# Destinations along the free axis: spread from the transposed local ones by identity columns, and no second load

## The edit

The second load of the destinations and its table in DRAM go, with the three VectorE instructions that made the table. Instead ScalarE copies `LT`, the transposed local destinations (one row for each column and head), once more, as bf16. For each 512 edges TensorE multiplies with a column of the identity, broadcast to 125 columns, which puts one row of `LTb` on all 125 partitions, 128 edges a matmul, 4 matmuls. The values are local to the tile, so one bias (minus the partition's number) does for all units, and one ScalarE instruction of 512 columns does what two of 256 did. VectorE's scan, which writes over `LT`, now waits for the second copy.

```diff
@@ -107,7 +107,6 @@
 
 
         pack_d = nc.dram_tensor("edge_pack", [EPAD, 2], I32).ap()
-        dst_d = nc.dram_tensor("edge_dst", [2, EPAD], BF16).ap()
         ubase_d = nc.dram_tensor("unit_base", [KU * P], F32).ap()
         q_d = nc.dram_tensor("edge_q", [EPAD], F32).ap()
         unit_d = nc.dram_tensor("unit_table", [KU * P, 2], I32).ap()
@@ -125,8 +124,7 @@
         unit_i = sb("unit_i", [1, KU * P], I32)
         ubase = sb("ubase", [P, KU * P])
         unit_j = sb("unit_j", [1, KU * P], I32)
-        unode = sb("unode", [P, KU * P])
-        ones_bf = sb("ones_bf", [2, TN], BF16)
+        minus_n = sb("minus_n", [P, 1])
         eps_ln = sb("eps_ln", [P, 1])
         eps_bn = sb("eps_bn", [P, 1])
         ad = [sb(f"ad{l}", [TN, NT * HEADS[l]]) for l in (0, 1)]
@@ -181,9 +179,6 @@
                 dstz = sb("dstz", [EP, EC], F32, sc)
                 pack_t = sb("pack_t", [EP, EC, 2], I32, sc)
                 pad_pack = sb("pad_pack", [P, C, 2], I32, sc)
-                pad_hl = sb("pad_hl", [P, 2, C], BF16, sc)
-                lo_i = sb("lo_i", [EP, EC], I32, sc)
-                hl = sb("hl", [EP, 2, EC], BF16, sc)
                 base = sb("base", [P, NT], F32, sc)
                 ub = sb("ub", [P, KU], F32, sc)
                 pad_q = sb("pad_q", [P, C], F32, sc)
@@ -299,15 +293,14 @@
                         sp.wait_ge(S("pack_made"), 1)
                         for c in CUTS:
                             sp.dma_start(pack_d[0:E, :].rearrange("(p c) k -> p c k", p=EP)[c], pack_t[c, :, :]).then_inc(S("pack_out"), 16)
-                            sp.dma_start(dst_d[:, 0:E].rearrange("k (p c) -> p k c", p=EP)[c], hl[c, :, :]).then_inc(S("pack_out"), 16)
                         sp.wait_ge(S("unit_out"), 32)
                         sp.dma_start(ubase[:, :], ubase_d.rearrange("(o u) -> o u", o=1).broadcast_to([P, KU * P])).then_inc(S("ubase_in"), 16)
                         sp.dma_start(unit_j[:, :], unit_d.rearrange("(o u) t -> o u t", o=1)[:, :, 1], allow_slow_non_contiguous=True).then_inc(S("unit_in"), 16)
                         sp.dma_start(unit_i[:, :], unit_d.rearrange("(o u) t -> o u t", o=1)[:, :, 0], allow_slow_non_contiguous=True).then_inc(S("unit_in"), 16)
                         for i in range(NG - 5, NG + 2):
                             slot(i, i % 4, i // 4)
-                        sp.wait_ge(S("pad_out"), 80)
-                        sp.wait_ge(S("pack_out"), 2 * ND)
+                        sp.wait_ge(S("pad_out"), 64)
+                        sp.wait_ge(S("pack_out"), ND)
                         sp.wait_ge(S("unit_in"), 32)
                     else:
                         run(sp, slot)
@@ -603,11 +593,7 @@
                         if l == 0 and isinstance(i, int) and i == 3:
                             v.wait_ge(S("src_in"), ND)
                             nc.vector.tensor_copy(pack_t[:, :, 0], src_t[:, :])
-                            nc.vector.tensor_copy(pack_t[:, :, 1].bitcast(F32), dst_t[:, :])
-                            nc.vector.tensor_scalar(lo_i[:, :], dst_t[:, :], P - 1, None, ALU.bitwise_and).then_inc(S("lo"), 1)
-                            v.wait_ge(S("lo"), 1)
-                            nc.vector.tensor_copy(hl[:, 1, :], lo_i[:, :])
-                            nc.vector.tensor_tensor(hl[:, 0, :], dst_t[:, :], lo_i[:, :], ALU.subtract).then_inc(S("pack_made"), 1)
+                            nc.vector.tensor_copy(pack_t[:, :, 1].bitcast(F32), dst_t[:, :]).then_inc(S("pack_made"), 1)
                     run(v, slot)
                     if l == 1:
                         v.wait_ge(S("bn_std"), 1)
@@ -623,7 +609,7 @@
                             nc.vector.tensor_tensor(bi_c[:, q, :, :], bi_c[:, q, :, :], etab[:, :, o + 2, :], ALU.add)
                     if l == 0:
                         v.wait_ge(S("ubase_in"), 16)
-                        nc.vector.tensor_scalar(unode[:, :], ubase[:, :], nid[:, 0:1], -1.0, ALU.add, ALU.mult)
+                        nc.vector.tensor_scalar(minus_n[:, :], nid[:, 0:1], -1.0, None, ALU.mult)
                         nc.vector.memset(fresh[:, 0:1], 1.0)
                         step(nc.vector.tensor_tensor(fresh[:, 1:KU * P], ubase[:, 1:KU * P], ubase[:, 0:KU * P - 1], ALU.not_equal))
                         nc.vector.tensor_scalar(fresh[:, :], fresh[:, :], -0.5, 2.0 * BIG, ALU.add, ALU.mult)
@@ -643,7 +629,8 @@
             own = [u for u in range(U) if u not in FUSED[l]]
             NA = len(own)
             pack = sb(p + "pack", [P, RING, Q, 2], I32, sc)
-            drow = sb(p + "drow", [2, U, UE], BF16, sc)
+            LTb = sb(p + "LTb", [QH, P], BF16, sc)
+            pick_row = sb(p + "pick_row", [QH, QH], BF16, sc)
             if l == 1:
                 qe = sb(p + "qe", [P, RING, Q], F32, sc)
                 b = sb(p + "b", [P, RING, Q, H], F32, sc)
@@ -726,10 +713,10 @@
             with nc.Block() as block:
                 @block.sync
                 def _(sp):
-                    regs = [[sp.alloc_register(f"{p}start{k}_{u}") for u in range(U)] for k in range(2)]
+                    regs = [sp.alloc_register(f"{p}start{u}") for u in range(U)]
 
                     def slot(i, r, t):
-                        if not has(i, 0) and not has(i, 1):
+                        if not has(i, 0):
                             return
                         if late(i, RING):
                             after(sp, p + f"rows_in{r}", filled(t, r, RING, 16 * Q))
@@ -739,27 +726,17 @@
                         if l == 1 and late(i, RING):
                             after(sp, p + "b", i - (RING - 1))
                             held(sp, p + "slot_seen")
-                        if has(i, 0):
-                            sp.reg_load(regs[0], unit_i[0:1, bass.ds(i * U, U)])
+                        sp.reg_load(regs, unit_i[0:1, bass.ds(i * U, U)])
+                        for u in range(U):
+                            s = sp.snap(regs[u], min_val=0, max_val=E)
+                            landed = S(p + f"first_pack{u}") if i == 0 else S(p + f"pack_in{r}")
+                            sp.dma_start(pack[:, r, u * C:(u + 1) * C, :],
+                                         pack_d[bass.ds(s, UE), :].rearrange("(p c) k -> p c k", p=P)).then_inc(landed, 16)
+                        if l == 1:
                             for u in range(U):
-                                s = sp.snap(regs[0][u], min_val=0, max_val=E)
-                                landed = S(p + f"first_pack{u}") if i == 0 else S(p + f"pack_in{r}")
-                                sp.dma_start(pack[:, r, u * C:(u + 1) * C, :],
-                                             pack_d[bass.ds(s, UE), :].rearrange("(p c) k -> p c k", p=P)).then_inc(landed, 16)
-                            if l == 1:
-                                for u in range(U):
-                                    s = sp.snap(regs[0][u], min_val=0, max_val=E)
-                                    sp.dma_start(qe[:, r, u * C:(u + 1) * C],
-                                                 q_d[bass.ds(s, UE)].rearrange("(p c) -> p c", p=P)).then_inc(S(p + f"q_in{r}"), 16)
-                        if has(i, 1):
-                            sp.reg_load(regs[1], unit_i[0:1, bass.ds(i * U - U, U)])
-                            for u in range(U):
-                                s = sp.snap(regs[1][u], min_val=0, max_val=E)
-                                v_ = u // 2
-                                if u % 2 == 0 and late(i, 2):
-                                    after(sp, p + "spread", i * V - 2 * V + (v_ + 1))
-                                    held(sp, p + "spread_seen")
-                                sp.dma_start(drow[:, u, :], dst_d[:, bass.ds(s, UE)]).then_inc(S(p + f"drow_in{(r - 1) % RING}"), 16)
+                                s = sp.snap(regs[u], min_val=0, max_val=E)
+                                sp.dma_start(qe[:, r, u * C:(u + 1) * C],
+                                             q_d[bass.ds(s, UE)].rearrange("(p c) -> p c", p=P)).then_inc(S(p + f"q_in{r}"), 16)
                     run(sp, slot)
 
                 @block.gpsimd
@@ -793,11 +770,16 @@
                             if not one:
                                 return
                             if v_ == 0:
-                                pe.wait_ge(S(p + f"drow_in{r1}"), filled(t, r, 1, 16 * U))
+                                pe.wait_ge(S(p + "LTb"), i)
+                            if isinstance(i, int) and i == 1 and v_ == 0:
+                                pe.wait_ge(S(p + "pick_row"), 1)
                             if v_ >= 2 or late(i, 2):
                                 after(pe, p + "mt_abs", i * V - V + (v_ - 1))
-                            nc.tensor.matmul(bank[2 + v_ % 2][0:TN, :], ones_bf[:, :], drow[:, 2 * v_:2 * v_ + 2, :].rearrange("k u e -> k (u e)"),
-                                             start=True, stop=True).then_inc(S(p + "spread"), 1)
```

(22 more changed lines are left out.)

## What the kernel has to compute

```python
# L0: N = 6250 nodes, 256 wide, 100000 edges and 6250 loops, 4 heads of 64
h = (x @ W).reshape(N, HEADS, HEAD_DIM)
e = a_src[src] + a_dst[dst]
e = jax.nn.leaky_relu(e, NEG_SLOPE)
m = jax.ops.segment_max(e, dst, num_segments=N)
e = jnp.exp(e - m[dst])
denom = jax.ops.segment_sum(e, dst, num_segments=N)
alpha = e / denom[dst]
msg = alpha[:, :, None] * h[src]
out = jax.ops.segment_sum(msg, dst, num_segments=N)
...
x = x + _L0_gnn_ref(_layernorm(x, axis=-1), edge_index, ...)
x = x + _L0_ffn_ref(_layernorm(x, axis=-1)[None], ...)[0]
x = x + _L1_gnn_ref(_layernorm(x, axis=-1), edge_attr_64, ..., src, dst)
x = x + _L1_ffn_ref(_layernorm(x, axis=-1)[None], ...)[0]
```

## The kernel as it stood

| what | value |
|---|---|
| median of 3 runs | 4344.1 us |
| the profiled execution's own time | 4370.65 us |
| its span | 4368.8 us |
| busy over the span | PE 75%, PE weight load 57%, VectorE (DVE) 67%, ScalarE (ACT) 36%, GpSimd (POOL) 48% |
| 400 to 800 us (first attention), of 400 us | PE 272.9, DVE 360.7, ACT 153.3, POOL 305.8 us with 310 gathers |
| 800 to 1200 us (first attention) | PE 282.2, DVE 353.6, ACT 149.3, POOL 307.3 us with 305 gathers |
| 2200 to 2600 us (second attention) | PE 263.8, DVE 237.7, ACT 142.1, POOL 304.8 us with 313 gathers |
| spread matmuls of the second load, 2200 to 3000 us | 156 of 400 ns, their weight loads 130 ns |
| placing, ScalarE | 928 of 125x256 at 464 ns, 464 of 125x512 at 723 ns |

### One profiled run, no edit

How to read it: one execution, slowest core, us unless ns; L and a number is a source line. 1 busy time by engine, 2 the same in 40 slices (tenths; PEclk the granted TensorE clock), 3 DMA queues, 4 the chain that set the end, 5 groups by cost and what they waited for, 6 DMA issues and landing times. The chain is left out here.

```text
span 4368.8 us, 73734 instructions
## 1 busy us (share of the span) xinstructions
PE 3282.1 (75%) x15898; PEld 2469.4 (57%) x15898; DVE 2921.5 (67%) x9594; ACT 1557.5 (36%) x4357; POOL 2098.1 (48%) x2122
## 2 busy tenths in 40 slices
PE   6477666677666789964566666666658999999999
PEld 4244444444444578853344444444437888888888
DVE  5598889888887866755556556556557765454554
ACT  3233333333332214432333333333333333333433
POOL 3777777777771024446777777777750000000000
PEclk9577777776776569987677777777779999999999
DMA  5344444444454137744444444444462000000000
GB/s 145 99 105 104 105 106 106 102 105 104 105 100 88 44 94 191 191 126 122 107 106 106 106 105 106 105 105 106 106 76 72 8 6 7 5 7 7 5 7 8
DMA packets 379249, 372.18 MB, mean 85 GB/s; under 512 B 246016, under 2 KB 305580, under 8 KB 378634
## 3 DMA queue, kind: packets, MB, share of 16 engines
q0 software_dynamic: 99072, 273.04, 25.3%
q1 hardware_dynamic: 277994, 94.55, 9.9%
q10 hardware_dynamic: 1818, 0.74, 0.1%
HBM read 326.48 MB, written 41.60 MB: 84 GB/s over the span
## 5 line engine op out<-in xcount | busy, mean ns | idle before, releaser
L781 POOL DMA_INDIRECT g_G<-rows,g_pack x1856 | 1830.0, 986 | 604.7 <-issue 476.9
L814 PE MATMUL bank<-g_G,g_MB 128*125 128x260 f32 x1856 | 679.6, 514 | 180.6 <-DVE acc L1020 179.4
L1020 DVE SCALAR_TENSOR_TENSOR acc<-acc,g_c,bank 125x65 f32 (+1 forms) x2320 | 618.0, 315 | 147.8 <-PE bank L814 72.2
L814 PE MATMUL bank<-g_G,g_M 128*125 128x257 f32 x1856 | 632.3, 488 | 20.7 <-DVE acc L1020 20.5
L814 PEld LDWEIGHTS bank<-g_G,g_MB 128*125 128x125 f32 x1856 | 433.0, 251 | 332.6 <-DVE acc L1020 212.6
L1318 ACT ACTIVATE e_h<-bank,bn_shift,bn_scale 128x250 f32<-128x250 f32 x800 | 401.3, 556 | 532.7 <-PE bank L1271 412.5
L885 ACT ACTIVATE g_mt_d<-bank,unode 125x256 bf16<-125x256 f32 x928 | 384.6, 464 | 507.9 <-PE bank L799 507.6
L814 PEld LDWEIGHTS bank<-g_G,g_M 128*125 128x125 f32 x1856 | 417.4, 241 | 147.3 <-DVE acc L1020 26.5
L1442 DVE SCALAR_TENSOR_TENSOR X<-bank,e_cw,X 125x256 f32 (+1 forms) x400 | 175.1, 479 | 408.4 <-PE bank L1280 406.2
L1280 PE MATMUL bank<-e_w,e_h 128*125 128x256 f32 x1400 | 334.2, 382 | 20.7 <-ACT e_h L1318 16.6
L919 ACT COPY g_LT<-bank 64x128 f32<-64x128 f32 (+1 forms) x116 | 29.8, 257 | 870.0 <-PE bank L829 862.3
(11 more groups left out here) (325 smaller groups left out, 4542.7 us busy)
## 6 DMA issues: line engine op xcount, KB each, us to landing
g_G<-rows,g_pack POOLq DMA_INDIRECT x1856
acc<-in_edge_attr SPq DMA_DIRECT2D x50, 476.0 KB
g_pack<-edge_pack SPq DMA_DIRECT2D x928, 2.0 KB
g_drow<-edge_dst SPq DMA_DIRECT2D x928, 1.0 KB
expert_out<-x_y SPq DMA_DIRECT2D x54, 256.0 KB
g_qe<-edge_q SPq DMA_DIRECT2D x464, 1.0 KB
rows<-acc SPq DMA_DIRECT2D x25, 227.5 KB
rows<-n_T SPq DMA_DIRECT2D x25, 224.9 KB
```

Of the source, the lines that this page charges most:

```text
L781: nc.gpsimd.indirect_dma_start(G[:, r, q, :], None, rows_d[l], bass.IndirectOffsetOnAxis(ap=pack[:, r, q, 0:1], axis=0)).then_inc(S(p + f" ...
L814: mm_ = nc.tensor.matmul(sum_bank(r, k, u)[0:TN, 0:HW], left, G[:, rk, q, :], start=(c == 0), stop=(c == C - 1))
L1020: ins = nc.vector.scalar_tensor_tensor(at, at, c1[:, rk, u, h:h + 1], sum_bank(r, k, u)[0:TN, h * W:(h + 1) * W], ALU.mult, ALU.add)
```

## A guess before measuring

GpSimd's row gathers were taken to pace both attention stages, leaving slots unchanged. First-stage savings of 2 us, plus 0.5 to 1 us for bias setup, were taken as 3 us off 4344: 4341 us, range 4330 to 4351.

## Measured

The kernel needs nearly the same time, 0.38% less.

The kernel after takes 4327.9 us, median of 7 runs (4325.1 to 4333.4), against 4344.1 us before on the same chip (7 runs, 4340.6 to 4346.9). The ratio is 0.9962, 95% interval 0.9951 to 0.9973: 16 us less, about 12 to 21. The forecast was 4341 us, 3 us less, in a range of 4330 to 4351.

The account below looks back on a forecast made before the run.

Parts of the forecast that it names:

- the slots keep their length: Both attention stages: slots stay at 20.5 to 20.9 us, since the change touches nothing on GpSimd.
- The additions: Each attention slot: one more small ScalarE copy and more small matmuls, under 1 us, fit into PE's wait of about 2 us.
- the strongest way to a longer time: First attention: small matmuls over 2.5 us dearer, or VectorE's scan held by the second copy; slots 0.6 us over GpSimd's, 4376 us.
- In both attention stages GpSimd sets the pace: Both attentions: 16 gathers a slot at 1.25 us each give 20.1 us, against slots of 20.5 to 20.9 us.
- I count 2 us for these, at most 4, and 0.5 to 1 us for the smaller bias setup: First stage: removed VectorE table instructions and 0.4 MB store save 2 us, at most 4; smaller bias setup 0.5 to 1.
- some tenths: End of each attention: the three slots that drain it can move by some tenths of a us.

## Review

### Why the prediction was wrong, and where it was right

**The main cause.** The change gained 16 us (ratio 0.9962) where 3 us were forecast, and little of it came from the work that it saves in the attentions. Two parts make up most, 11 us: the destination table that is no longer made and stored in the first stage, 6.1 us (with the table put back alone the first gather came at 117.2 us, without it at 111.1 us), and 5 us in a loop of the sort, whose code is the same: its stretch takes 188.2 us before and 182.8 us after. With 32 idle semaphore increments added to VectorE's stream ahead of it, the kernel before does the same stretch in 183.6 us, and the whole in 0.9984 of its time (0.9976 to 0.9993). The change moved that loop to a better place in the instruction stream.

**That the slots keep their length: right.** A slot (the work on eight units, 58 in an attention) of the first attention takes 20.43 us in a typical trace of the kernel before and 20.46 us after, one of the second 20.49 and 20.47 us. The additions (a bf16 copy on ScalarE, 16 small matmuls for four wide ones) fit in: in a slot of the trace after the copy ends at 914.50 us, and VectorE's scan, which waits for it, begins at 917.02 us. With two placings of 256 columns instead of one of 512 the slots stayed too, at 20.41 and 20.48 us. TensorE did not become the limit, which was named as the strongest way to a longer time (4376 us).

**"In both attention stages GpSimd sets the pace": half wrong.** It had hardly a wait of over 0.3 us in either, but that does not make it the pacer. Its gathers, 0.95 us each, stretch: in the first attention one that starts while VectorE compares two SBUF operands for the incidence matrix ends only 0.96 us after that instruction. With one operand moved to PSUM the kernel before took 4317.1 us instead of 4348.6 us; the second attention went to 20.00 us a slot, the first stayed at 20.34 us, with GpSimd waiting 42 times. So something else paces the first, VectorE by its busy time there (365.1 of 400 us), though no run shortened its chain to show it. That the slots were forecast right all the same was luck as far as the first attention goes: the change shortened neither engine's chain. By the Trainium skill (SBUF — State Buffer, "Who interferes with whom") this is a shared read interface; the run without the second SBUF input agrees, with 0.6 us of stretch left in the first attention, where the second trace of the kernel before has 24.2 us.

**"I count 2 us for these, at most 4, and 0.5 to 1 us for the smaller bias setup": the mis-sized term, the first stage.** "These" are the instructions that make the destination table and its store. The instructions were worth 2.1 us, as read. The stores were taken for a small addition, but SyncE issues them ahead of the last loads of `X`: VectorE waited 4.7 us for `X` with them and 2.7 us without. The bias setup gave nothing that shows: with the table alone put back the first gather came at 117.2 us, against 117.1 us before. All of it is 6.1 us in these traces, where 2.5 to 3 were put, and none of that is the bias. In four other traces of kernels that make the table the first gather came at 119.1 to 119.7 us.

**The missing terms.** The sum had none for the stages that the change does not touch, where 5 us came from the sorting loop's place in the instruction stream and 1.2 to 1.6 us from the expert stage (281.8 to 282.2 us with the second loads, 280.2 to 280.6 us without them, in eight traces; why is open). For the drain of each attention it had "some tenths", and the end of the second moved by more: GpSimd's wait in the last slot is 4.6 to 8.5 us with the second loads and 2.4 to 3.3 us without them, of which about 1.5 us comes back in the tail. With the loads put back beside the table it went from 3.2 to 8.5 us, in one trace each; the total did not move measurably (0.9969 of the time before, against 0.9974 with the table alone).

**The sum as measured.** 6.1 us of the first stage, 5.3 of the sort and 1.4 of the expert stage, and some 2 to 3 us net at the end of the second attention, make about 15 of the 16 us; the rest is within the variation of single traces. By this sum the time without the loop's part would be near 4333 us, inside the range: the first stage, mis-sized by 3 us, would not alone have put it outside.

**What the one trace of before hid.** Its execution took 27 us more than the median, and 21 us of that lay in the first attention, by gathers held for 46.1 us instead of 24.2. Compared with the trace after, it would have told of a gain of 0.4 us a slot that did not exist; a second trace of the same kernel took it away.

### What to carry to other kernels

An engine without idle time is not yet the one that paces: look at whether its instructions are longer than their shortest, and at what runs beside them. When a load or a store goes, look at what stood behind it in the same queue, not only at its own size. And when a change of 5 us is to be judged, compare the untouched stages of both traces first; here a tight loop of 25 instructions lost 0.2 us an iteration by its place alone, which any edit ahead of it can give or take.

### What the runs showed of the hardware that had not been expected

- A tight loop's iteration took 2.24 us or 2.035 us with the same instructions, by its place in VectorE's stream; behind the branch VectorE's next instruction came after 0.29 us in one place and 0.19 us in the other.
- Gathers by indirect DMA on GpSimd, 0.95 us each, waited for the end of any incidence instruction (two SBUF inputs, 0.67 us, or 1.26 us for two in a row) that was running when they started: 99% of their excess in the first attention of the first trace. Gathers that started in the 1.21 us instruction with one PSUM input kept to 0.963 us in the kernel before, and those that started in VectorE's short ones with two SBUF inputs (up to 0.37 us long) to 1.03 us. Taking one input from PSUM made the kernel before 32 us faster, twice what the change itself gave, and cost that instruction nothing that shows (672 ns in the median with either).
- Two executions of one kernel, 4370.7 and 4351.4 us, differed by 22 us in how long gathers of the first attention were held (46.1 against 24.2 us), by how VectorE's instructions fell on the gathers' starts.
